# Dense experts of an audio tower: biases added by VectorE with the gates, rows turned back by TensorE transposes

## The chip, the core and the metric

The kernel runs on one core of a Trainium2 chip. The metric is the device time of one execution in microseconds (us). Five engines work side by side and meet only through semaphores: TensorE (PE in the profile; its weight loads are listed apart, as PEld), VectorE (DVE), ScalarE (ACT), GpSimd (POOL) and SyncE (SP), which here only issues DMAs. Differences of 0.2%, about 5 us, are what a measurement of this kernel can tell from no change.

## The reference

Sixteen sequences of 375 frames with 128 features go through a convolution over time (371 frames are left), and two layers of attention and experts. The change lies in the last block, where every token of a sequence goes through all eight experts and the results are mixed by a softmax gate:

```python
gate = jax.nn.softmax(y @ gate_W + gate_b, axis=-1)
hid = jax.nn.gelu(jnp.einsum('bnd,edf->bnef', y, W1) + b1)
eo = jnp.einsum('bnef,efd->bned', hid, W2) + b2
out = jnp.einsum('bned,bne->bnd', eo, gate)
...
h = h + _L1_ffn_ref(...)
```

Here d = 128, f = 512 and e = 8. The bias `b2` of each expert is multiplied by that expert's gate, so the sum over experts of gate times `b2` has to reach the output in some way.

## The kernel before

The program is a row of phases with a barrier between them. The last phase is the dense experts, some 530 us of the whole, and only it and three lines that prepare it are touched.

In this phase the activations lie transposed: 128 features on the partitions, the 371 tokens of one sequence along the free axis. One step `n` is one expert `e` of one sequence `seq`; there are 16 x 8 = 128 steps. All f32 products are made as three f16 products of high and low halves.

- PE, `up(n)` (lines 1854 to 1856): for each of four chunks `c` of 128 hidden features three products of 371 columns into PSUM bank `c`. Then `down_to(n - 1)` (lines 1866 to 1869): twelve products of 371 columns into bank 4 or 5.
- ACT (line 1904): four Gelus per step, with the first bias, from PSUM to `hid` in SBUF as f32.
- DVE, per step: for two chunks at a time a cast to f16 (`hid_hi`, line 1928) and a subtraction (`hid_lo`, line 1930), for step n + 1, twice; then the product of `down_to(n)`'s PSUM with the gates of the expert, `gated` (line 1939). The gates lie in `gateB`, which a DMA has spread over all 128 partitions.
- POOL (lines 1954 and 1957): copies `gated` of the first expert into `acc` and adds that of the others to it, one operation per step, as soon as `gated` is there.
- PE, `rows_out(seq)` (lines 1875 to 1884), once per sequence, after `down_to` of step 8 seq + 9: for each of three tiles of tokens two f32 products into one place of bank 6 or 7. The first (line 1882) is `gateT` (8 x tokens) with `b2` (8 x 128), the biases weighted by the gates; the second (line 1883) is `acc` with the identity, which turns the tile from features x tokens to tokens x features. An f32 product is issued as two instructions in each of which weights are loaded.
- DVE, `add_rows(seq)` (line 1915): after the next `gated`, three additions of these rows to `h_all`; SP then stores them (line 1831).

The order on each engine is that of its loop; there is no scheduler in this phase. PE runs `up(n)`, `down_to(n - 1)` and, where due, `rows_out`, without an interruption that the code asks for; a step is 24 products. DVE runs its five operations a step in the same fixed order. SP issues for each sequence three stores and then four loads: `yT_hi`, `yT_lo`, `gateB` (1,484 KB) and `gateT` (11.6 KB), each behind the semaphore of the buffer that it fills.

In the profile the digits of names are left out: `s_m_b` is `b1` or `b2` of the second layer, `s_arena` is the area in which nearly all buffers lie, `bank` is PSUM, `s_c_ident` is the identity.

Of the kernel before, what the change touches and what calls it, by code (L numbers as in the profile page):

```python
# [15 lines left out]
P = 128  # L16
# [255 lines left out]
def tower(nc, w, out):  # L272
    with ExitStack() as ctx:
# [3 lines left out]
        def signal(name):  # L277
            return ctx.enter_context(nc.semaphore(name))
# [197 lines left out]
        for q in SLOTS:  # L476
            d = Dense()
            halves.append(d)
            at = 0
            arena = slots[q].arena  # L480
            d.gateB = arena[:, at:at + E * T].rearrange("p (e n) -> p e n", e=E)
            at += E * T
            d.hid = arena[:, at:at + FC * T].rearrange("p (c n) -> p c n", c=FC)
            at += FC * T
            d.hid_hi, d.hid_lo = (arena[:, a:a + FC * TP // 2].bitcast(F16).rearrange("p (c n) -> p c n", c=FC)[:, :, 0:T]
                                  for a in (at, at + FC * TP // 2))
            at += FC * TP
            d.yT_hi, d.yT_lo = (arena[:, a:a + TP // 2].bitcast(F16)[:, 0:T] for a in (at, at + TP // 2))
            at += TP
            d.gated, d.acc = arena[:, at:at + T], arena[:, at + T:at + 2 * T]  # L490
            at += 2 * T
            d.gateT = arena[0:E, at:at + T]
            at += T
            assert at <= ARENA
        for d in halves:
            q = halves.index(d)
            d.y_loaded, d.gateB_loaded, d.gateT_loaded = (signal(f"{n}_loaded{q}") for n in ("yT", "gateB", "gateT"))

        def flat(x):
            k = len(x.shape)  # L500
# [67 lines left out]
        def tile(t):  # L568
            return slice(P * t, P * (t + 1))
# [1235 lines left out]
        with nc.Block() as block:  # L1805
# [6 lines left out]
            @block.sync  # L1812
            def _(sp):
                def fetch(seq):
                    d = halves[seq % 2]
                    if seq >= 2:
                        sp.wait_ge(s["hid_psum"], FC * E * (seq - 1))
                    sp.dma_start(d.yT_hi, yT_hi_all[seq]).then_inc(d.y_loaded, 16)  # L1818
                    sp.dma_start(d.yT_lo, yT_lo_all[seq]).then_inc(d.y_loaded, 16)
                    if seq >= 2:  # L1820
                        sp.wait_ge(s["gated"], E * (seq - 1))
                    sp.dma_start(flat(d.gateB), gateT_all[seq].rearrange("e n -> (e n)").partition_broadcast(P))\
                        .then_inc(d.gateB_loaded, 16)
                    if seq >= 2:
                        sp.wait_ge(s["out_psum"], seq - 1)
                    sp.dma_start(d.gateT, gateT_all[seq]).then_inc(d.gateT_loaded, 16)

                def store(seq):
                    sp.wait_ge(s["h_ready"], seq + 1)
                    for t in range(NT):  # L1830
                        sp.dma_start(out[seq, P * t:P * t + ROWS[t], :], h_all[0:ROWS[t], seq, t, :]).then_inc(s["h_stored"], 16)

                fetch(0)
                fetch(1)
                for seq in range(B):
                    store(seq)
                    if seq + 2 < B:
                        fetch(seq + 2)
                sp.wait_ge(s["h_stored"], 16 * NT * B)

            @block.tensor
            def _(pe):
                mm = nc.tensor.matmul

                def up(n):
                    seq, e = divmod(n, E)
                    d = halves[seq % 2]
                    if e == 0:
                        pe.wait_ge(d.y_loaded, 32 * (seq // 2 + 1))
                    for c in range(FC):  # L1850
                        if n:
                            pe.wait_ge(s["gelu_done"], FC * (n - 1) + c + 1)
                        to = hid_bank(n, c)
                        mm(to, up_hi[:, e, tile(c)], d.yT_hi, start=True, stop=False)  # L1854
                        mm(to, up_hi[:, e, tile(c)], d.yT_lo, start=False, stop=False)  # L1855
                        mm(to, up_lo[:, e, tile(c)], d.yT_hi, start=False, stop=True).then_inc(s["hid_psum"], 1)  # L1856

                def down_to(n):
                    e = n % E
                    d = halves[n % 2]  # L1860
                    if n >= 2:
                        pe.wait_ge(s["gated"], n - 1)
                    to = bank[:, 4 + n % 2, 0:T]
                    for c in range(FC):
                        pe.wait_ge(s["hid_hi"], 2 * n + c // 2 + 1)
                        mm(to, down_hi[:, e, c, :], d.hid_hi[:, c, :], start=c == 0, stop=False)  # L1866
                        mm(to, down_lo[:, e, c, :], d.hid_hi[:, c, :], start=False, stop=False)  # L1867
                        pe.wait_ge(s["hid_lo"], 2 * n + c // 2 + 1)
                        i = mm(to, down_hi[:, e, c, :], d.hid_lo[:, c, :], start=False, stop=c == FC - 1)  # L1869
                    i.then_inc(s["down_psum"], 1)  # L1870

                def rows_out(seq):

                    d = halves[seq % 2]
                    pe.wait_ge(d.gateT_loaded, 16 * (seq // 2 + 1))
                    pe.wait_ge(s["summed"], E * (seq + 1))
                    if seq >= 2:
                        pe.wait_ge(s["h_ready"], seq - 1)
                    for t in range(NT):
                        to = bank[0:ROWS[t], 6 + seq % 2, tile(t)]  # L1880
                        at = slice(P * t, P * t + ROWS[t])
                        mm(to, d.gateT[:, at], res["m1_b2"][:], start=True, stop=False)  # L1882
                        i = mm(to, d.acc[:, at], ident[:], start=False, stop=True)  # L1883
                    i.then_inc(s["out_psum"], 1)

                LAG = 3
                for n in range(N + LAG):
                    if n < N:
                        up(n)
                    if 1 <= n <= N:  # L1890
                        down_to(n - 1)
                    if n >= E + LAG - 1 and (n - LAG + 1) % E == 0:
                        rows_out((n - LAG + 1) // E - 1)
# [14 lines left out]
            def _(dve):  # L1908
# [11 lines left out]
                for n in range(-1, N + LAG):  # L1920
                    if n + 1 < N:
                        d = halves[(n + 1) % 2]
                        for c in range(0, FC, 2):
                            some = slice(c, c + 2)
                            dve.wait_ge(s["gelu_done"], FC * (n + 1) + c + 2)
                            if n >= 1 and c == 0:
                                dve.wait_ge(s["down_psum"], n)
                            v.tensor_copy(d.hid_hi[:, some, :], d.hid[:, some, :]).then_inc(s["hid_hi"], 1)  # L1928
                            dve.wait_ge(s["hid_hi"], 2 * (n + 1) + c // 2 + 1)
                            v.tensor_tensor(d.hid_lo[:, some, :], d.hid[:, some, :], d.hid_hi[:, some, :], ALU.subtract)\  # L1930
                                .then_inc(s["hid_lo"], 1)
                    if 0 <= n < N:
                        seq, e = divmod(n, E)
                        if e == 0:
                            dve.wait_ge(halves[seq % 2].gateB_loaded, 16 * (seq // 2 + 1))
                        dve.wait_ge(s["down_psum"], n + 1)
                        if n >= 2:
                            dve.wait_ge(s["summed"], n - 1)
                        v.tensor_tensor(halves[n % 2].gated, bank[:, 4 + n % 2, 0:T], halves[seq % 2].gateB[:, e, :], ALU.mult)\  # L1939
                            .then_inc(s["gated"], 1)  # L1940
                    if n >= E + LAG - 1 and (n - LAG + 1) % E == 0:
                        add_rows((n - LAG + 1) // E - 1)

# [17 lines left out]
def layout(i):  # L1961
# [20 lines left out]
    for pre, src, wg, bg in (("m0_", "L0_ffn_", "Ws", "bs"), ("m1_", "L1_ffn_", "gate_W", "gate_b")):  # L1982
        w[pre + "Wg"] = a(f[src + wg])
        w[pre + "bg"] = twice(f[src + bg])
        w[pre + "W1"] = a(f[src + "W1"].transpose(1, 0, 2))
        w[pre + "b1"] = a(f[src + "b1"].reshape(E, FC, P).transpose(2, 0, 1))
        w[pre + "W2"] = a(f[src + "W2"].reshape(E, FC, P, C).transpose(2, 0, 1, 3))
        w[pre + "b2"] = a(f[src + "b2"])

    w["m0_b12"] = rows_of(np.concatenate([f["L0_ffn_b1"], f["L0_ffn_b2"]], 1), 2)  # L1990
    del w["m0_b1"], w["m0_b2"]
# [34 lines left out]
```

## Time and profile before

| what | value |
|---|---|
| median of 3 runs | 2525.73 us (2525.12 to 2527.98) |
| the profiled execution | 2529.46 us |
| its span, first to last instruction | 2527.7 us |
| PE, DVE, ACT, POOL busy over the span | 88%, 62%, 44%, 16% |
| granted TensorE clock, mean | 0.895 |

The profiled execution is 3.73 us above the median; 1.8 us of it lie outside the span. Busy shares over the whole span mix phases that have different limits. The rows below are from the last phase (about 1,992 us to the end), except where a row of an earlier phase is the nearest one to an operation that the change brings in. A row of the timeline gives the start in us, the length in us, the engine, the line, the operation, its result and operands with shapes, how many are merged in it (x2), and in brackets how long the engine sat idle before it and what released it. PE's lengths overlap, since products are pipelined: their pace is the distance between starts.

### The profile page before, as it was taken

How to read it: one execution, taken by the hardware profiler on the slowest of the kernel's cores; microseconds unless marked ns; L12 is line 12 of the kernel's file. 1: busy time of each engine (PE TensorE's matmuls, PEld its weight loads, DVE VectorE, ACT ScalarE, POOL GpSimd, SP SyncE). 2: the span in 40 equal slices, each digit the busy share in tenths (PEclk: the TensorE clock that was granted, in tenths of full speed). 3: DMA queues.
4: the chain of work that ended last, by engine and by line, in shares of the span. 5: the costliest groups of instructions: out<-in, count | busy, mean ns of one | idle time of the engine just before them, and what ended most of it. 6: DMA issues, size and time to landing. Idle time of an engine off the chain costs nothing. (4 is left out here: it accounts for less than half of the span.)

```text
span 2527.7 us, 36695 instructions
## 1 busy us (share of the span) xinstructions
PE 2232.6 (88%) x13376; PEld 1396.6 (55%) x13376; DVE 1576.7 (62%) x3383; ACT 1105.8 (44%) x2321; POOL 395.8 (16%) x463
## 2 busy tenths in 40 slices
PE   5989889888899984997888888888888799999999
PEld 2545445544445543774555655665665466666665
DVE  6364555555555543555465566566655599999997
ACT  4555555444455551333333343334333344444444
POOL 0011111110100000002212223112110122222222
PEclk7988888888888887998798898999998799999999
DMA  4000100010000000111000000000000111111111
GB/s 140 10 24 16 25 21 23 19 53 19 21 21 19 16 16 27 55 52 41 16 11 13 22 23 25 14 11 10 17 14 7 62 59 49 52 56 61 62 62 37
DMA packets 63014, 82.31 MB, mean 33 GB/s; under 512 B 12446, under 2 KB 57174, under 8 KB 60406
## 3 DMA queue, kind: packets, MB, share of 16 engines
q1 hardware_dynamic: 54836, 63.59, 8.6%
q0 software_dynamic: 5168, 14.51, 1.8%
q8 instruction: 109, 1.79, 0.3%
q10 hardware_dynamic: 2834, 1.88, 0.3%
q14 instruction: 67, 0.55, 0.1%
HBM read 50.16 MB, written 13.83 MB: 25 GB/s over the span
## 5 line engine op out<-in xcount | busy, mean ns | idle before, releaser
L1904 ACT ACTIVATE s_arena<-bank,s_m_b 128x371 f32<-128x371 f32 x512 | 254.7, 571 | 266.8 <-PE bank L1856 266.8
L1930 DVE TENSOR_TENSOR s_arena<-s_arena 128x742 f16<-128x742 f32 x256 | 282.7, 1104 | 8.8
L794 PE MATMUL bank<-s_arena,s_V 128*128 128x371 f32 (+1 forms) x768 | 265.7, 481 | 13.8 <-ACT s_arena L920 13.8
L794 PEld LDWEIGHTS bank<-s_arena,s_V 128*128 128x128 f32 (+1 forms) x768 | 140.0, 191 | 97.9 <-issue 29.1
L996 DVE TENSOR_REDUCE s_Mx<-bank 128x2 f32<-128x742 f32 x192 | 172.1, 925 | 25.6 <-PE bank L762 23.6
L1928 DVE CAST s_arena<-s_arena 128x742 f16<-128x742 f32 x256 | 143.2, 559 | 47.7 <-ACT s_arena L1904 47.7
L1854 PE MATMUL bank<-s_arena,s_up_hi 128*128 128x371 f16 x512 | 165.3, 323 | 6.8 <-DMA s_arena<-yT_lo_all 6.8
L1957 POOL TENSOR_TENSOR s_arena<-s_arena 128x371 f32<-128x371 f32 x112 | 113.7, 1015 | 348.7 <-DVE s_arena L1939 348.7
L1855 PE MATMUL bank<-s_arena,s_up_hi 128*128 128x371 f16 x512 | 165.1, 323 | 0.0
L1856 PE MATMUL bank<-s_arena,s_up_lo 128*128 128x371 f16 x512 | 165.1, 323 | 0.0
L762 PE MATMUL bank<-s_arena 64*128 64x371 f16 x384 | 124.4, 426 | 45.4 <-DVE s_Mx L996 42.1
L1869 PE MATMUL bank<-s_arena,s_down 128*128 128x371 f16 x512 | 164.4, 321 | 0.1
L1866 PE MATMUL bank<-s_arena,s_down 128*128 128x371 f16 x512 | 164.4, 321 | 0.0
L1867 PE MATMUL bank<-s_arena,s_down 128*128 128x371 f16 x512 | 164.4, 321 | 0.0
L1783 POOL TENSOR_TENSOR s_rstd<-s_ve,s_power 128x3 f32<-128x3 f32 (+1 forms) x48 | 64.9, 1352 | 602.9 <-DVE s_ve L1611 457.7
L909 ACT ACTIVATE s_arena<-bank 128x371 f32<-128x371 f32 x384 | 156.1, 480 | 5.2 <-PE bank L785 2.8
L1059 POOL TENSOR_TENSOR s_rstd<-s_ve,s_power 128x3 f32<-128x3 f32 x32 | 27.9, 871 | 723.5 <-DVE s_ve L964 723.5
L784 PE MATMUL bank<-s_arena 128*128 128x371 f16 x384 | 125.1, 327 | 6.2 <-ACT s_arena L896 6.2
L884 ACT ACTIVATE s_arena<-bank 64x384 f16<-64x384 f32 x256 | 124.2, 485 | 10.7 <-PE bank L685 6.2
L785 PE MATMUL bank<-s_arena,s_KB 73*128 73x371 f16 x384 | 125.1, 326 | 0.0
L1519 ACT ACTIVATE s_arena<-bank 128x512 f32<-128x512 f32 x96 | 57.3, 597 | 134.7 <-PE bank L1365 134.3
L1375 PEld LDWEIGHTS bank<-s_arena 128*64 128x64 f32 x1536 | 100.6, 143 | 24.8 <-issue 17.3
(300 smaller groups left out, 4762.7 us busy)
## 6 DMA issues: line engine op xcount, KB each, us to landing
s_arena<-gateT_all SPq DMA_DIRECT2D x16, 1484.0 KB, 6.6
s_arena<-s_arena SPq DMA_DIRECT2D x160, 96.0 KB, 2.1
s_down<-in_m_W POOLq DMA_DIRECT2D x3, 2048.0 KB, 8.0
s_arena<-sorted_x SPq DMA_DIRECT2D x54, 64.0 KB, 1.8
sorted_y<-s_arena SPq DMA_DIRECT2D x54, 64.0 KB, 1.5
s_rows_in<-in_x SPq DMA_DIRECT2D x14, 187.5 KB, 2.4
s_h0T<-s_arena SPq DMA_DIRECT2D x128, 1.5 KB
s_Wo<-in_m_W POOLq DMA_DIRECT2D x8, 256.0 KB, 3.1
```

What stands on the lines that cost most here:

```text
L794: n = mm(bank[:, z.b + 3, 0:T], z.V[0:ROWS[k], k, hd // 2, D0 * (hd % 2):D0 * (hd % 2) + 2 * D0], z.P[0:ROWS[k], hd % 2, k, :], start=k == ...
L909: fn(z.P[:, i % 2, t, :], bank[:, z.b + t, 0:T], ACT.Exp, scale=ROOT).then_inc(s["exp_done"], 1)
L996: v.tensor_reduce(z.Mx[:, 2 * i:2 * i + 2], bank[:, b:b + 2, 0:T], AX, ALU.max)\
L1854: mm(to, up_hi[:, e, tile(c)], d.yT_hi, start=True, stop=False)
L1855: mm(to, up_hi[:, e, tile(c)], d.yT_lo, start=False, stop=False)
L1856: mm(to, up_lo[:, e, tile(c)], d.yT_hi, start=False, stop=True).then_inc(s["hid_psum"], 1)
L1866: mm(to, down_hi[:, e, c, :], d.hid_hi[:, c, :], start=c == 0, stop=False)
L1867: mm(to, down_lo[:, e, c, :], d.hid_hi[:, c, :], start=False, stop=False)
L1869: i = mm(to, down_hi[:, e, c, :], d.hid_lo[:, c, :], start=False, stop=c == FC - 1)
L1904: nc.scalar.activation(d.hid[:, c, :], hid_bank(n, c), ACT.Gelu_apprx_tanh, bias=res["m1_b1"][:, e, c:c + 1]).then_inc(s["gelu_done"], 1)
L1928: v.tensor_copy(d.hid_hi[:, some, :], d.hid[:, some, :]).then_inc(s["hid_hi"], 1)
L1930: v.tensor_tensor(d.hid_lo[:, some, :], d.hid[:, some, :], d.hid_hi[:, some, :], ALU.subtract)\
```

## The change

The biases `b2` are laid out with features on the partitions (128 x 8, one column per expert; before: 8 x 128). DVE's product of `down_to`'s result with the gates becomes one operation that first adds the expert's column of `b2` and then multiplies by the gates. So `acc` holds the biases already, and `rows_out` is left with turning three tiles: three transposes take the place of six f32 products. The buffer `gateT`, its DMA, its semaphores and PE's wait for it go.

```diff
-            d.gateT = arena[0:E, at:at + T]
-            at += T
...
-            d.y_loaded, d.gateB_loaded, d.gateT_loaded = (signal(f"{n}_loaded{q}") for n in ("yT", "gateB", "gateT"))
+            d.y_loaded, d.gateB_loaded = (signal(f"{n}_loaded{q}") for n in ("yT", "gateB"))
...
-                    if seq >= 2:
-                        sp.wait_ge(s["out_psum"], seq - 1)
-                    sp.dma_start(d.gateT, gateT_all[seq]).then_inc(d.gateT_loaded, 16)
...
-                mm = nc.tensor.matmul
+                mm, tr = nc.tensor.matmul, nc.tensor.transpose
...
-                    pe.wait_ge(d.gateT_loaded, 16 * (seq // 2 + 1))
                     pe.wait_ge(s["summed"], E * (seq + 1))
                     if seq >= 2:
                         pe.wait_ge(s["h_ready"], seq - 1)
                     for t in range(NT):
-                        to = bank[0:ROWS[t], 6 + seq % 2, tile(t)]
-                        at = slice(P * t, P * t + ROWS[t])
-                        mm(to, d.gateT[:, at], res["m1_b2"][:], start=True, stop=False)
-                        i = mm(to, d.acc[:, at], ident[:], start=False, stop=True)
+                        i = tr(bank[0:ROWS[t], 6 + seq % 2, tile(t)], d.acc[:, P * t:P * t + ROWS[t]], ident[:])
                     i.then_inc(s["out_psum"], 1)
...
-                        v.tensor_tensor(halves[n % 2].gated, bank[:, 4 + n % 2, 0:T], halves[seq % 2].gateB[:, e, :], ALU.mult)\
-                            .then_inc(s["gated"], 1)
+                        v.scalar_tensor_tensor(halves[n % 2].gated, bank[:, 4 + n % 2, 0:T], res["m1_b2"][:, e:e + 1],
+                                               halves[seq % 2].gateB[:, e, :], ALU.add, ALU.mult).then_inc(s["gated"], 1)
...
-        w[pre + "b2"] = a(f[src + "b2"])
+        w[pre + "b2"] = a(f[src + "b2"].T)
```

On PE the last products of a `down_to`, the first `rows_out` and the start of the next `up` stand like this before (line 1869 ends `down_to`, 1882 has the biases, 1883 the identity, 1854 begins `up`):

```order
L1869 MATMUL bank<-s_arena,s_down 128x371 [waits experts_hid_lo]
L1882 MATMUL bank<-s_m_b,s_arena 128x128 [waits experts_summed,gateT_loaded0]
L1883 MATMUL bank<-s_c_ident,s_arena 128x128
L1882 MATMUL bank<-s_m_b,s_arena 128x128
L1883 MATMUL bank<-s_c_ident,s_arena 128x128
L1882 MATMUL bank<-s_m_b,s_arena 115x128
L1883 MATMUL bank<-s_c_ident,s_arena 115x128
L1854 MATMUL bank<-s_arena,s_up_hi 128x371 [waits experts_gelu_done]
```

And like this with the change, whose lines are numbered a little lower (1864 ends `down_to`, 1874 has the transposes, 1849 begins `up`):

```order
L1864 MATMUL bank<-s_arena,s_down 128x371 [waits experts_hid_lo]
L1874 MATMUL bank<-s_c_ident,s_arena 128x128 [waits experts_summed]
L1874 MATMUL bank<-s_c_ident,s_arena 128x128
L1874 MATMUL bank<-s_c_ident,s_arena 115x128
L1849 MATMUL bank<-s_arena,s_up_hi 128x371 [waits experts_gelu_done]
```

The place of `rows_out` among the steps stays; six products have become three transposes, and one wait of three (two for the first sequences) is gone. The order on DVE, ACT, POOL and SP is the same but for the new operation on DVE and the 16 loads that SP no longer issues.

## Rows read from the trace of the kernel before

**Rows 1.** The page, first line: the span.

```profile
span 2527.7 us, 36695 instructions
```

**Rows 2.** Windows; length, busy us (instructions) per engine, granted clock, DMA share, GB/s.

```profile
core 0: us, PE busy (x) PEld busy (x) DVE busy (x) ACT busy (x) POOL busy (x), PEclk, DMA share, GB/s
1006.00:1134.00 128.00, 126.98 (x946) 102.92 (x945) 66.63 (x156) 45.76 (x104) 0.00 (x0) 1.00 0.18 52
2069.90:2102.60 32.70, 32.70 (x206) 20.44 (x204) 29.66 (x44) 15.90 (x32) 7.86 (x8) 1.00 0.19 60
```

**Rows 3.** Timeline of PE around the first rows_out, and the second.

```profile
2036.63 0.32 PE L1869 MATMUL bank<-s_arena,s_down 128*128 128x371 f16 x1
2036.88 0.48 PE L1882 MATMUL bank<-s_m_b,s_arena 8*128 8x128 f32 x2
2037.29 0.49 PE L1883 MATMUL bank<-s_c_ident,s_arena 128*128 128x128 f32 x2
...
2039.26 0.32 PE L1854 MATMUL bank<-s_arena,s_up_hi 128*128 128x371 f16 x1
2039.41 0.32 PE L1855 MATMUL bank<-s_arena,s_up_hi 128*128 128x371 f16 x1
...
2063.82 0.32 PE L1866 MATMUL bank<-s_arena,s_down 128*128 128x371 f16 x1
...
2069.59 0.48 PE L1882 MATMUL bank<-s_m_b,s_arena 8*128 8x128 f32 x2
```

**Rows 4.** Timeline of PE in an earlier phase: four transposes between f16 products.

```profile
1075.97 0.38 PE L1199 MATMUL bank<-s_m_b,s_pick 128*128 128x512 f16 x1
1076.18 0.60 PE L1205 MATMUL bank<-s_c_ident,s_arena 128*128 128x128 f32 x4
1076.62 0.22 PE L1213 MATMUL bank<-s_m_b,s_pick 128*128 128x128 f16 x1
```

**Rows 5.** Timeline of DVE over one sequence, from its gap to the next.

```profile
2038.12 0.54 DVE L1939 TENSOR_TENSOR s_arena<-bank,s_arena 128x371 f32<-128x371 f32 x1
2041.01 0.55 DVE L1928 CAST s_arena<-s_arena 128x742 f16<-128x742 f32 x1 [2.35 <-ACT s_arena L1904]
2041.59 0.93 DVE L1930 TENSOR_TENSOR s_arena<-s_arena 128x742 f16<-128x742 f32 x1
...
2060.04 0.54 DVE L1928 CAST s_arena<-s_arena 128x742 f16<-128x742 f32 x1
2060.61 1.45 DVE L1930 TENSOR_TENSOR s_arena<-s_arena 128x742 f16<-128x742 f32 x1
...
2063.41 0.54 DVE L1939 TENSOR_TENSOR s_arena<-bank,s_arena 128x371 f32<-128x371 f32 x1
2063.86 0.54 DVE L1928 CAST s_arena<-s_arena 128x742 f16<-128x742 f32 x1
...
2070.69 0.54 DVE L1939 TENSOR_TENSOR s_arena<-bank,s_arena 128x371 f32<-128x371 f32 x1
```

**Rows 6.** Timeline of POOL: the addition into acc, in the gap and in a full step.

```profile
2038.73 0.84 POOL L1957 TENSOR_TENSOR s_arena<-s_arena 128x371 f32<-128x371 f32 x1 [2.74 <-DVE s_arena L1939]
...
2060.20 1.07 POOL L1957 TENSOR_TENSOR s_arena<-s_arena 128x371 f32<-128x371 f32 x1 [2.75 <-DVE s_arena L1939]
```

**Rows 7.** DVE groups by line and shape: count | busy us, mean ns | idle before.

```profile
L1637 DVE SCALAR_TENSOR_TENSOR s_arena<-s_arena,s_c_rows,bank 128x384 f16<-128x384 f16 x32 | 18.8, 612 | 12.0 <-ACT s_arena L1502 11.6
L1591 DVE TENSOR_TENSOR s_arena<-bank,s_arena 128x384 f32<-128x384 f32 x32 | 16.8, 551 | 2.1 <-ACT s_arena L1502 2.0
L1735 DVE SCALAR_TENSOR_TENSOR s_h_all<-s_rows_in,s_top_all,s_h_all 128x128 f32<-128x128 f32 x32 | 9.6, 339 | 12.2 <-DMA s_rows_in<-sorted_y,s_place_i 12.2
L1915 DVE TENSOR_TENSOR s_h_all<-bank,s_h_all 128x128 f32<-128x128 f32 x32 | 7.6, 280 | 4.4 <-PE bank L1883 4.4
```

**Rows 8.** Timeline of the end: the last rows_out, its weight loads and the additions behind it.

```profile
2520.03 0.29 PEld L1882 LDWEIGHTS bank<-s_m_b,s_arena 8*128 8x128 f32 x2 [1.95 <-issue]
...
2523.45 0.69 DVE L1915 TENSOR_TENSOR s_h_all<-bank,s_h_all 128x128 f32<-128x128 f32 x3 [4.42 <-PE bank L1883]
```

**Rows 9.** Timeline of the start: DVE's first work that waits for the constants.

```profile
19.57 0.69 DVE L557 TENSOR_TENSOR s_Wq_lo<-s_arena,s_Wq_hi 128x512 f16<-128x512 f32 x1 [16.57 <-DMA s_c_count<-in_c_count]
```

## The prediction

> **What bounds the kernel now.** I read the timeline of the last phase first, since the change lies there alone, then the windows, then the groups of DVE. PE runs a step of 24 products without a gap: starts lie 0.15 to 0.16 us apart [rows 3]. One sequence takes 32.71 us, from the first `rows_out` at 2036.88 to the second at 2069.59 [rows 3], and in such a window PE is busy 32.70 of 32.70 us at a granted clock of 1.00, its upper level of 2.4 GHz [rows 2]. So PE sets the pace, and `rows_out` is paid in full: the last product before it starts at 2036.63, the next ordinary one would follow at 2036.79, and it comes at 2039.26 [rows 3]. That is 2.47 us per sequence. The other 30.24 us are the 192 products of eight steps.
>
> The reader should then look at DVE, which seems to have room (29.66 of 32.70 us busy [rows 2]) and hardly has any. Its starts follow each other without a gap but one: after `gated` at 2038.12 it waits 2.35 us for the Gelus, while PE is in `rows_out` and the first products of the next step [rows 5]. In a full step it is at its limit: 2060.04 to 2063.86, 3.82 us a step [rows 5], against 30.24 / 8 = 3.78 us on PE. It falls behind within a sequence and recovers in the gap. From the first cast at 2041.01 to the last `gated` at 2070.69, plus the 0.45 us that separate a `gated` from the next cast (2063.41 to 2063.86) [rows 5], a sequence is 30.13 us of DVE time. The engine that comes second is 2.6 us behind the first, about as much as the change takes from the first.
>
> **The change part by part.**
>
> *PE, `rows_out`.* Removed: 2.47 us. Added: three f32 transposes with the same identity. The earlier phase has four of them amid f16 products: the first starts at 1076.18, the f16 product behind them at 1076.62 [rows 4], so 0.11 us each, with no gap on either side (a product of 512 columns starts 0.21 us ahead of them, which is its own pace). Three are 0.33 us. Today's entry costs 0.09 us more than the pace (2036.88 against 2036.79 [rows 3]), with three waits ahead of it; I leave it in though one wait goes: 0.42 us. Bounds: 0.33 us if the entry vanishes; 0.82 us if a transpose takes the pace of a pass of today's f32 products (0.41 us per pair of passes, 2036.88 to 2037.29 [rows 3], so 3 x 0.21) with 0.1 us on each side. PE then needs 30.24 + 0.42 = 30.66 us a sequence (30.57 to 31.06).
>
> *DVE, the bias.* 128 times a product of two operands becomes an add and a product with a scalar per partition. The nearest row has one operand in PSUM and a scalar per partition: 612 ns for 384 elements, where the plain product of that shape takes 551 ns [rows 7]. So 0.061 us more each; 128 elements from SBUF against the plain addition from PSUM say the same (339 and 280 ns [rows 7]). Eight make 0.49 us a sequence. Bounds: nothing, if the fetch of the scalar hides behind the operation ahead; twice that, 0.98 us. Below nothing I exclude, since every such row is longer than its plain partner.
>
> The Trainium skill speaks against this operation ("Vector Engine (DVE) Microarchitecture Reference", section "Points that are easy to get wrong"): a scalar-tensor-tensor operation with two SBUF sources that are not bf16 runs at half throughput. By it each operation would take about twice its streaming time if PSUM counted as such a source, the third rival below. The trace doesn't agree: the row with two f32 sources in SBUF has 339 ns for 128 elements and the one with 384 has 612 [rows 7], the same slope as the plain operations.
>
> *DVE and POOL, the gap.* POOL's addition starts 0.1 us after `gated` ends. In a full step it overlaps the subtraction, which then takes 1.45 us instead of 0.93 [rows 5], and POOL itself 1.07 instead of 0.84 [rows 6]. In the step after `rows_out` this collision is missing today: POOL works from 2038.73 to 2039.57 [rows 6], in DVE's gap, and the subtraction at 2041.59 has 0.93 us [rows 5]. PE's saving takes the gap away: the cast that waits until 2041.01 would be ready 2.05 us sooner, at 2038.96; DVE is free at 2038.57 before the change and some ten times 0.061 us later with it, at about 2039.2. So the cast follows `gated` at once, as in a full step, and the collision comes back: 0.52 us a sequence (bounds: 0 and 0.52). I take it whole, as in the full steps. DVE then needs 30.13 + 0.49 + 0.52 = 31.14 us a sequence (30.13 to 31.63).
>
> *What is late next.* 31.14 is more than PE's 30.66, so DVE takes over. PE can run ahead of it at first: the product that needs a step's first f16 halves starts at 2063.82 [rows 3], and they are ready at 2062.06 [rows 5], 1.76 us of margin. At 0.48 us a sequence this is gone after four, and PE then waits for DVE's subtraction. That does not move the end, which the last `gated` sets.
>
> *Edits at nothing.* The waits, the area and the loads of `gateT` go; nothing waited for the loads in the phase, and on SP they stand last, behind a `gateB` load that nobody waits for. `b2` is loaded once at the start in another shape; the work that needs the constants waits for another load, the last one [rows 9], so I give it nothing, with 0.5 us either way. The other two waits of `rows_out` are for POOL's addition two steps earlier and for an old `add_rows`, and stay covered.
>
> *The end.* The last `rows_out` has nothing beside it: from 2520.03 to the additions at 2523.45, 3.42 us [rows 8]. Three transposes take 3 x 0.11 us and the 0.27 us that the last needs to come out (0.60 for four at 0.11 [rows 4]), with a weight load ahead some 0.67 us: 2.75 saved. DVE's six operations after the last but one `rows_out` give back 6 x 0.061 = 0.37, the collision 0.52. That leaves 1.86 us.
>
> **The sum.** Fifteen `rows_out` lie inside the phase: 15 x (32.71 - 31.14) = 23.6 us; with the end 25.4 us. The profiled execution of 2529.46 us (span 2527.7 [rows 1]) becomes 2504.0 us. It lies 3.73 us above the median of the runs, so on the scale of the median, 2525.73, I forecast 2500.3 us.
>
> **The rivals.**
>
> 1. *PE stays the bound.* If the collision doesn't come back, DVE needs 30.62 us and PE's 30.66 set the pace: 15 x 2.05 = 30.8, at the end 2.4: 2492.6 us. For it: the two numbers are close. Against: without the gap the cast stands where it stands in every full step, and there the collision is always seen.
>
> 2. *DVE is heavier than I count.* At twice the surcharge, 0.122 us, DVE needs 31.63 us: 15 x 1.08 = 16.2, the end 1.5: 2508 us. For it: a shape that no row has, PSUM with SBUF in f32 and a scalar. Against: two pairs of rows agree on 0.06.
>
> 3. *The operation runs at half rate, and the kernel gets slower.* The plain rows rise by 271 ns for 256 elements [rows 7], so 371 at half rate cost 0.39 us more. DVE needs 31.14 + 8 x 0.39 = 34.3 us: 15 x 1.6 = 24 us lost, at the end another half us: 2550 us. It decides from a surcharge of (32.71 - 30.65) / 8 = 0.26 us on. Against it are the four rows of [rows 7].
>
> 4. *The transposes cost TensorE its clock.* Were the granted clock to fall at every `rows_out` to 1.2 GHz for one step, each would cost 3.78 us: 15 x 3.78 = 57 us lost against 25 won, 2557 us. The Trainium skill has such a rule ("TensorE: Matmul & The Clock Gate", section "PE-mode transpose"): the full clock does not engage for transposes. In the trace the phase of [rows 4] has such transposes throughout, amid f16 products, at a granted clock of 1.00 [rows 2]; three in 195 instructions are fewer still.
>
> 5. *It doesn't do what it says*: the transposes come at the price of the products, or the entry to f32 weights costs what the six products cost, and nothing is left: 2525 us. The starts in [rows 4] speak against both.
>
> **How the numbers follow.** Forecast (DVE takes over, 2500.3 us, by itself 2496.5 to 2504.5, for 0.03 us in each surcharge or half a collision, 4 us in all): 0.62. Rival 1: 0.22. Rival 2: 0.10. Rivals 3 and 4: 0.02 each, slower. Rival 5: 0.02, half of it within 0.2%, which is about 5 us and what a measurement of this kernel can tell from no change. So faster 0.95, same 0.01, slower 0.04. The range reaches to rival 1 on one side and short of rival 2's end on the other: 2491.5 to 2506.
>
> **What would show it.** In the profile after: three transposes 0.11 us apart in each `rows_out`, and 0.4 us between the ordinary products around them; DVE's new operation at 0.60 us instead of 0.54; no gap on DVE after `rows_out`, and 1.45 us for the first subtraction there; a period of 31.1 us; and, after some sequences, gaps of about half a us per sequence on PE that end with DVE's subtraction. If DVE still waits there for the Gelus, PE stayed the bound and rival 1 holds. If the new operation has 0.66 us or more, DVE's surcharge was too small; at 0.9 us or more, or at a granted clock under 1.00, the sign of the forecast is wrong.

## The result

The changed kernel takes 2498.74 us (median of six runs, 2488.15 to 2507.15), the kernel before 2525.85 us beside it (six runs, 2515.66 to 2532.09). The ratio is 0.990 with a 95% interval of 0.9877 to 0.9924, so the change makes the kernel about 1% faster, 27 us. 2500.3 us were forecast. The interval spans 0.5%: the 0.2% named at the outset can't be told from the whole time of six runs.

Runs of either kernel spread over some 15 to 20 us, and the two profiled executions lie 37 us apart in their spans (2527.7 and 2490.6 us), more than the change can give. Of the six runs of the changed kernel the longer had the lower mean granted clock (0.903 at 2488.15 us, 0.895 at 2507.15 us), while in the last phase it is 1.00 in both profiles. So the rest of the 37 us should lie ahead of that phase, and the start of the phase, the first product of `up`, shows it:

```profile
L1854 PE MATMUL bank<-s_arena,s_up_hi x512: 321/321/519, 1995.2 to 2513.7; 128*128 128x371 f16 x171
```

```profile
L1849 PE MATMUL bank<-s_arena,s_up_hi x512: 320/322/517, 1985.0 to 2477.7; 128*128 128x371 f16 x171
```

These are the views of one line, before and after (durations, then the first and the last start). The phase began at 1995.2 us in the one and at 1985.0 us in the other, 10.2 us apart in work that the change touches only by the load of `b2`. So all comparisons below are of the last phase alone, from this start to the end of the span: 532.5 us before, 505.6 us after, 26.9 us less. A second profile of the changed kernel began the phase 4.6 us later (1989.6) and needed 505.7 us for it.

### The profile page after: what moved, and what is told of

It is laid out like the page before. It is cut to its first block and busy times, and to the rows that moved or that the text cites. A ratio compares the mean times of both kernels' runs of the same rounds, so it can differ in the third digit from the quotient of the medians.

```text
span 2490.6 us, 36389 instructions
## 1 busy us (share of the span) xinstructions
PE 2193.8 (88%) x13232; PEld 1364.1 (55%) x13232; DVE 1588.4 (64%) x3383; ACT 1105.3 (44%) x2321; POOL 397.9 (16%) x463
## 5 line engine op out<-in xcount | busy, mean ns | idle before, releaser
L1921 DVE TENSOR_TENSOR s_arena<-s_arena 128x742 f16<-128x742 f32 x256 | 290.3, 1134 | 8.8
```

## The profile after

Line numbers are those of the changed kernel: 1849 begins `up`, 1864 ends `down_to`, 1874 has the transposes, 1919 and 1921 are DVE's cast and subtraction, 1930 is its new operation, 1948 POOL's addition. First the timeline of PE around the first `rows_out`, which answers to [rows 3]:

```profile
2026.74 0.32 PE L1864 MATMUL bank<-s_arena,s_down 128*128 128x371 f16 x1
2026.90 0.49 PE L1874 MATMUL bank<-s_c_ident,s_arena 128*128 128x128 f32 x3
2027.22 0.32 PE L1849 MATMUL bank<-s_arena,s_up_hi 128*128 128x371 f16 x1
```

The three transposes begin at the ordinary pace (0.16 us after the product ahead) and the next product follows 0.32 us later. Where `rows_out` took 2.47 us it takes 0.32. Next the timeline of DVE, against [rows 5], and of POOL, against [rows 6]:

```profile
2029.23 0.54 DVE L1919 CAST s_arena<-s_arena 128x742 f16<-128x742 f32 x1
2029.81 1.45 DVE L1921 TENSOR_TENSOR s_arena<-s_arena 128x742 f16<-128x742 f32 x1
...
2060.30 0.54 DVE L1919 CAST s_arena<-s_arena 128x742 f16<-128x742 f32 x1
```

```profile
2029.40 1.07 POOL L1948 TENSOR_TENSOR s_arena<-s_arena 128x371 f32<-128x371 f32 x1 [2.80 <-DVE s_arena L1930]
```

This is the step after `rows_out`. The gap of 2.35 us on DVE is gone, POOL's addition now falls on the subtraction there too, and it takes 1.45 us. From the first cast of this sequence to that of the next are 31.07 us. The waits of the whole phase, after and then before:

```profile
PEld bank L1864 <- DVE s_arena L1921: 23.2, 79, 1.3
DVE s_arena L1919 <- ACT s_arena L1895: 10.0, 3, 9.4
```

```profile
DVE s_arena L1928 <- ACT s_arena L1904: 47.7, 18, 10.0
PEld bank L1869 <- DVE s_arena L1930: 0.5, 1, 0.5
```

The columns are who waited for whom, us in total, times, the longest. DVE waited 18 times for the Gelus, about once per sequence; now 3 times (the 9.4 us are the start of the phase). PE's weight loads now wait 79 times for DVE's subtraction, where they waited once. The chain of work that ended last says it shortest, on the two pages, before and after:

```profile
PE 20%; DVE 1%; issue 0%; DMA 0%; SPq 0%; DVEq 0%
```

```profile
DVE 15%; issue 4%; PE 1%; DVEq 0%; DMA 0%; POOLq 0%; POOL 0%; ACT 0%; SPq 0%
```

The phase has gone from PE's chain to DVE's. A window of one sequence late in the phase shows how little this can be seen in busy time, which answers to [rows 2]; PE's lengths overlap, so it counts as busy through its short waits:

```profile
2400.00:2431.06 31.06, 31.06 (x197) 18.66 (x196) 30.51 (x45) 15.89 (x33) 8.03 (x8) 1.00 0.19 62
```

## The experiments

Two theories went to the chip. D: DVE sets the pace of the phase at 31.06 us a sequence, and PE, with 30.57 us of its own, waits for it. P: PE still sets it. Periods below are the distance from the second `rows_out` to the fifteenth, divided by 13; the phase is measured as above.

| kernel | period, us | phase, us |
|---|---|---|
| before | 32.71 | 532.5 |
| changed (two profiles) | 31.02, 31.02 | 505.6, 505.7 |
| e1 plain product | 30.57 | 498.0 |
| e7 constant operand | 30.57 | 498.3 |
| e6 one cast on ScalarE | 30.57 | 497.5 |
| e5 POOL one column | 30.57 | 497.0 |
| e4 transposes twice | 31.00 | 506.2 |
| e4 transposes four times | 31.55 | 513.7 |
| e2 identity products kept | 31.00 | 506.0 |
| e3 transposes alone | 32.28 | 525.6 |
| e8 products of 128 rows | 31.57 | 513.7 |
| e9 products together | 31.57 | 513.9 |

A period of about 31.0 us is a mean of two levels. PE starts with a lead over DVE and runs at its own need until the lead is used up; then it goes at DVE's pace. The changed kernel has 30.57 and 30.62, then 31.05 to 31.06; e4 with two rounds has 30.89 four times and e2 30.90 five times, and both go over to 31.03 to 31.05.

**The changed kernel again**, unedited, beside e6 on one chip.

> The changed kernel once more, beside e6 on the same chip. Theory D (VectorE sets the pace of the last phase): first transposes of two neighbouring rows_out 31.06 us apart from the third sequence on, as in its first profile; the phase from its first up product to the end 505.6 us.

Single periods were 30.57, 30.61, then 31.05 or 31.06 to the end; the time 2496.91 us (six runs, ratio 0.990, 0.986 to 0.994).

**e1 and e7: what DVE's new operation costs.** In e1 the plain product stands again; in e7 the same add and product take a constant from the instruction. Neither adds `b2`.

```diff
-                        v.scalar_tensor_tensor(halves[n % 2].gated, bank[:, 4 + n % 2, 0:T], res["m1_b2"][:, e:e + 1],
-                                               halves[seq % 2].gateB[:, e, :], ALU.add, ALU.mult).then_inc(s["gated"], 1)
+                        v.tensor_tensor(halves[n % 2].gated, bank[:, 4 + n % 2, 0:T], halves[seq % 2].gateB[:, e, :], ALU.mult)\
+                            .then_inc(s["gated"], 1)
```

```diff
-                        v.scalar_tensor_tensor(halves[n % 2].gated, bank[:, 4 + n % 2, 0:T], res["m1_b2"][:, e:e + 1],
+                        v.scalar_tensor_tensor(halves[n % 2].gated, bank[:, 4 + n % 2, 0:T], 0.25,
                                                halves[seq % 2].gateB[:, e, :], ALU.add, ALU.mult).then_inc(s["gated"], 1)
```

> The changed kernel with the plain product with the gates on VectorE, the bias b2 left out. Transposes as in the change. Theory D: each operation 0.54 instead of 0.60 us, VectorE's need 31.06 - 0.49 = 30.57 us, the same as TensorE's own: period 30.6 us, the phase 7 us shorter than that of the changed kernel. Theory P: TensorE's work is the same, period 31.06 us.

> The changed kernel with a constant in the instruction in place of the column of b2 (so a wrong bias): the same add and product on VectorE, no scalar fetched per partition. If the 0.06 us come from fetching the scalar: 0.54 us an operation and a period of 30.6 us, as in e1. If they come from the second arithmetic operation: 0.60 us and 31.06 us.

The group of the operation (count, then busy us and mean ns) in the changed kernel, in e1 and in e7:

```profile
L1930 DVE SCALAR_TENSOR_TENSOR s_arena<-bank,s_m_b,s_arena 128x371 f32<-128x371 f32 x128 | 76.4, 597 | 0.4 <-PE bank L1864 0.4
```

```profile
L1930 DVE TENSOR_TENSOR s_arena<-bank,s_arena 128x371 f32<-128x371 f32 x128 | 68.7, 537 | 0.4 <-PE bank L1864 0.4
```

```profile
L1930 DVE SCALAR_TENSOR_TENSOR s_arena<-bank,s_arena 128x371 f32<-128x371 f32 x128 | 68.7, 537 | 0.4 <-PE bank L1864 0.4
```

The bias costs 60 ns an operation, and the whole of it is the operand that is fetched per partition: with a constant, the same two arithmetic operations take as long as the plain product. Both kernels run at 30.57 us a sequence, PE's own need; the 60 ns, in an operation that lies off PE, cost 7.3 to 7.6 us of the phase. P, which expected no difference, falls here. DVE's own need comes to the same figure in these two (31.06 - 8 x 0.06 = 30.58); that PE alone needs 30.57 is shown by e5 and e6, where DVE has time to spare.

**e4: more work for PE.** The loop over tiles in `rows_out` is run twice; in the second kernel the 2 is a 4.

```diff
-                    for t in range(NT):
+                    for t in list(range(NT)) * 2:
```

> The changed kernel with the three transposes of each rows_out made twice, into the same place. Theory D: TensorE's own need rises by 0.32 to 30.89 us and stays under VectorE's 31.06: period unchanged at 31.06 us, TensorE's waits for VectorE smaller by as much. Theory P: period 31.4 us, 5 us more.

> The same, four times. Theory D: TensorE's own need is 30.57 + 9 x 0.107 = 31.53 us, above VectorE's 31.06: period 31.5 us, 7 us more than the change, not 14. Theory P: 32.0 us, 14 us more. In both the granted clock tells whether twelve transposes in a row cost TensorE its level of 1.00.

Three transposes more are free: the later periods stay at DVE's 31.04, the phase is 0.6 us longer, and PE's waits for DVE shrink from 23.2 us to

```profile
PEld bank L1864 <- DVE s_arena L1921: 8.2, 27, 1.3
```

in the list of waits. Nine more are not: 31.55 us, as D has it. The timeline of PE with twelve in a row:

```profile
2031.41 0.32 PE L1864 MATMUL bank<-s_arena,s_down 128*128 128x371 f16 x1
2031.57 1.47 PE L1874 MATMUL bank<-s_c_ident,s_arena 128*128 128x128 f32 x12
2032.88 0.32 PE L1849 MATMUL bank<-s_arena,s_up_hi 128*128 128x371 f16 x1
```

1.31 us for twelve, 0.11 us each. The granted clock over 300 us of that phase:

```profile
2089.70:2389.70 300.00, 300.00 (x1944) 191.61 (x1943) 285.54 (x411) 150.71 (x305) 73.72 (x77) 1.00 0.18 60
```

It is 1.00, as before and after.

**e5: POOL's additions cut to one column.**

```diff
-                        g.tensor_tensor(d.acc, d.acc, halves[n % 2].gated, ALU.add).then_inc(s["summed"], 1)
+                        g.tensor_tensor(d.acc[:, 0:1], d.acc[:, 0:1], halves[n % 2].gated[:, 0:1], ALU.add).then_inc(s["summed"], 1)
```

> The changed kernel with GpSimd's additions cut to one column of 371 (so 7 of 8 experts are left out of the sum but for that column); its copies for the first expert stay. Theory D with the collision: VectorE's first subtraction of a step takes 0.93 instead of 1.45 us everywhere but behind the copy, its need falls by some 3.5 us a sequence to about 27.5, and TensorE's 30.57 us set the pace: period 30.57 us, a gap of about 2 us or more on VectorE per sequence. If the 1.45 us are not GpSimd's doing, the subtraction and the period of 31.06 us stay.

The group of DVE's subtraction in the changed kernel and in e5:

```profile
L1921 DVE TENSOR_TENSOR s_arena<-s_arena 128x742 f16<-128x742 f32 x256 | 290.3, 1134 | 8.8
```

```profile
L1921 DVE TENSOR_TENSOR s_arena<-s_arena 128x742 f16<-128x742 f32 x256 | 239.0, 934 | 8.8
```

51 us of DVE's time in this phase are POOL's doing, 3.2 us a sequence: the two engines hold each other up without any semaphore between these two operations, so "meet only through semaphores", said at the outset, is too strong. Without the 3.2 us PE sets the pace at 30.57 us.

**e6: a version whose last phase beats both.** One of the two casts of a step goes to ScalarE, which has the f32 result at hand.

```diff
...
-                        pe.wait_ge(s["hid_hi"], 2 * n + c // 2 + 1)
+                        pe.wait_ge(s["hid_hi1" if c >= 2 else "hid_hi"], n + 1)
...
+                    act.wait_ge(s["gelu_done"], FC * n + FC)
+                    if n >= 2:
+                        act.wait_ge(s["down_psum"], n - 1)
+                    nc.scalar.activation(d.hid_hi[:, 2:4, :], d.hid[:, 2:4, :], ACT.Copy).then_inc(s["hid_hi1"], 1)
...
-                            v.tensor_copy(d.hid_hi[:, some, :], d.hid[:, some, :]).then_inc(s["hid_hi"], 1)
-                            dve.wait_ge(s["hid_hi"], 2 * (n + 1) + c // 2 + 1)
+                            if c == 0:
+                                v.tensor_copy(d.hid_hi[:, some, :], d.hid[:, some, :]).then_inc(s["hid_hi"], 1)
+                            dve.wait_ge(s["hid_hi1" if c else "hid_hi"], n + 2)
```

> The changed kernel with one of VectorE's two casts per step moved to ScalarE, which stands idle for nearly half of the phase. Theory D: VectorE's need falls by 8 x 0.57 us a sequence, to about 26.5 us, and TensorE with its own 30.57 us (192 products and three transposes, nothing waited for) sets the pace: period 30.57 instead of 31.06 us, 15 x 0.49 = 7.3 us less in the phase, TensorE's waits for VectorE's subtraction gone. Theory P (TensorE already sets the pace, and its short waits for VectorE only shift work that would be late anyway): period 31.06 us, no gain. Theory A (ScalarE becomes the next bound, four Gelus and a cast of 742 elements, some 2.0 + 0.8 us a step against 3.78): would show as a period above 31.06 us.

ScalarE's new group, DVE's subtraction, and a window of 300 us of the phase:

```profile
L1900 ACT ACTIVATE s_arena<-s_arena 128x742 f16<-128x742 f32 x128 | 105.6, 825 | 4.0
```

```profile
L1926 DVE TENSOR_TENSOR s_arena<-s_arena 128x742 f16<-128x742 f32 x256 | 239.2, 935 | 20.5 <-ACT s_arena L1900 12.5
```

```profile
2093.90:2393.90 300.00, 300.00 (x1916) 187.94 (x1914) 252.78 (x345) 221.26 (x394) 62.93 (x79) 1.00 0.20 65
```

Period 30.57 us, phase 497.5 us, 8.1 to 8.2 us under the changed kernel (7.3 expected), with PE waiting for nobody in the steady part. DVE gained more than the cast, since its subtraction takes 935 ns in the mean, as in e5: POOL's addition now falls on DVE's wait and on the cast that is left (0.86 instead of 0.54 us, as at 2202.01 us of this trace). ScalarE is busy for 221 of 300 us, so theory A is out. The time of the whole is 2494.93 us (six runs, ratio to before 0.9882, 0.9844 to 0.992) against 2496.91 us beside it: the spread of the phases ahead covers a difference of 0.3%, and only the phase shows the gain.

**e2 and e3: each half of the change alone.** e2 has the biases on DVE and keeps the products with the identity; e3 has transposes, and keeps the products of gates with biases, into columns that nobody reads.

e2, from the changed kernel:

```diff
-                        i = tr(bank[0:ROWS[t], 6 + seq % 2, tile(t)], d.acc[:, P * t:P * t + ROWS[t]], ident[:])
+                        i = mm(bank[0:ROWS[t], 6 + seq % 2, tile(t)], d.acc[:, P * t:P * t + ROWS[t]], ident[:], start=True, stop=True)
```

e3, from the kernel before:

```diff
-                        mm(to, d.gateT[:, at], res["m1_b2"][:], start=True, stop=False)
-                        i = mm(to, d.acc[:, at], ident[:], start=False, stop=True)
+                        mm(bank[0:ROWS[t], 6 + seq % 2, NT * P:NT * P + P], d.gateT[:, at], res["m1_b2"][:], start=True, stop=True)
+                        i = nc.tensor.transpose(to, d.acc[:, at], ident[:])
```

> The change without its transposes: VectorE adds the biases, rows are still turned by three f32 products with the identity (six passes). Theory D: TensorE's own need is 30.24 + 6 x 0.207 = 31.5 us, above VectorE's 31.06, so TensorE sets the pace again: period 31.5 to 31.6 us, half a us of gap on VectorE after each rows_out, 15 x 0.5 = 7 us more than the change and some 17 us less than before. Theory P (TensorE's path is 31.06 us with the transposes): six passes for three transposes add 0.92 us, period 32.0 us, 14 us more than the change.

> The kernel before with transposes in place of the identity products, VectorE's product as it was; the bias products are still made, into unused columns, and their result is not added (the bias b2 is left out). Theory D: TensorE needs 30.24 + 0.32 + 3 x 0.41 + 0.1 of entry = 31.9 us, VectorE 30.6, so TensorE sets the pace: period 31.9 us, a gap on VectorE of over 1 us. Theory P: 31.06 + 1.24 = 32.3 us.

Neither came as expected. e2, put at 31.5 us a sequence, has 31.00 and a phase of 506.0 us: **the biases alone bring all of the gain, the transposes nothing, as long as DVE sets the pace.** (Its time: 2497.22 us, four runs, ratio 0.9901, 0.9882 to 0.9921.) e3 was put at 31.9 by D; its 32.28 us are the figure that P gave, but not for P's reason. Its timeline of PE, after e2's:

```profile
2030.99 0.32 PE L1864 MATMUL bank<-s_arena,s_down 128*128 128x371 f16 x1
...
2031.15 0.83 PE L1874 MATMUL bank<-s_c_ident,s_arena 128*128 128x128 f32 x6
...
2031.81 0.32 PE L1849 MATMUL bank<-s_arena,s_up_hi 128*128 128x371 f16 x1
...
2062.05 0.83 PE L1874 MATMUL bank<-s_c_ident,s_arena 128*128 128x128 f32 x6
...
2433.93 0.82 PE L1874 MATMUL bank<-s_c_ident,s_arena 128*128 128x128 f32 x6
...
2464.99 0.83 PE L1874 MATMUL bank<-s_c_ident,s_arena 128*128 128x128 f32 x6
```

```profile
2031.01 0.32 PE L1869 MATMUL bank<-s_arena,s_down 128*128 128x371 f16 x1
2031.26 0.48 PE L1882 MATMUL bank<-s_m_b,s_arena 8*128 8x128 f32 x2
2031.67 0.33 PE L1883 MATMUL bank<-s_c_ident,s_arena 128*128 128x128 f32 x1
2031.93 0.48 PE L1882 MATMUL bank<-s_m_b,s_arena 8*128 8x128 f32 x2
...
2033.21 0.32 PE L1854 MATMUL bank<-s_arena,s_up_hi 128*128 128x371 f16 x1
```

In e2 six passes of f32 products with the identity take 0.66 us, 0.11 us a pass and no entry. That is half of the 0.207 us a pass that I had read from [rows 3], and PE's need is 30.24 + 0.66 = 30.90, under DVE's 31.06. The first period shows the 30.90 (2031.15 to 2062.05), the fourteenth DVE's 31.06 (2433.93 to 2464.99). To PE the transposes are worth 0.33 us a sequence (30.90 against 30.57), which counts only where PE sets the pace, as in e6. In e3 the products with 8-row weights still take 0.41 us and each transpose behind them 0.26 instead of 0.11: 2.04 us in all, and 30.24 + 2.04 = 32.28 us is the period, PE's own. So D stands and its price for these products was wrong. What was it that cost 2.47 us?

**e8 and e9: where the 2.47 us came from.** e8 is the kernel before with a second identity product in place of the bias product; e9 is e3 with its three bias products first, then the transposes.

```diff
-                        mm(to, d.gateT[:, at], res["m1_b2"][:], start=True, stop=False)
+                        mm(to, d.acc[:, at], ident[:], start=True, stop=False)
```

e9, against e3:

```diff
                     for t in range(NT):
-                        to = bank[0:ROWS[t], 6 + seq % 2, tile(t)]
                         at = slice(P * t, P * t + ROWS[t])
                         mm(bank[0:ROWS[t], 6 + seq % 2, NT * P:NT * P + P], d.gateT[:, at], res["m1_b2"][:], start=True, stop=True)
-                        i = nc.tensor.transpose(to, d.acc[:, at], ident[:])
+                    for t in range(NT):
+                        to = bank[0:ROWS[t], 6 + seq % 2, tile(t)]
+                        i = nc.tensor.transpose(to, d.acc[:, P * t:P * t + ROWS[t]], ident[:])
```

> The kernel before, with the first of the two products of a tile (gates with biases, 8 rows in the weights) replaced by a second product of acc with the identity (128 rows): the bias is left out and the sum doubled, but passes, accumulation into one place, waits and places are those of before. If the 0.207 us a pass of before come from weights of 8 rows taking turns with weights of 128: 12 passes at 0.11 us as in the run with identity products alone, a rows_out of 1.4 us and a period of 31.65 us. If they come from two products into one place of PSUM: 0.207 us a pass, 2.47 us and 32.71 us.

> The run with transposes alone, its three products with 8-row weights one after the other and then the three transposes (the bias is left out, as there). If the cost lies in the turn from 8 rows to 128 and back: two turns instead of six, six passes at about 0.11 us and a rows_out of about 1.3 us, period 31.5 us. If it lies in each product with 8 rows: as in that run, 2.0 us and 32.28 us.

PE's timeline in e8 and then in e9:

```profile
2029.67 0.32 PE L1869 MATMUL bank<-s_arena,s_down 128*128 128x371 f16 x1
2029.83 0.39 PE L1882 MATMUL bank<-s_c_ident,s_arena 128*128 128x128 f32 x2
2030.05 0.39 PE L1883 MATMUL bank<-s_c_ident,s_arena 128*128 128x128 f32 x2
...
2031.15 0.32 PE L1854 MATMUL bank<-s_arena,s_up_hi 128*128 128x371 f16 x1
```

```profile
2030.50 0.32 PE L1869 MATMUL bank<-s_arena,s_down 128*128 128x371 f16 x1
2030.75 0.92 PE L1881 MATMUL bank<-s_m_b,s_arena 8*128 8x128 f32 x6
2031.61 0.55 PE L1884 MATMUL bank<-s_c_ident,s_arena 128*128 128x128 f32 x3
2031.99 0.32 PE L1854 MATMUL bank<-s_arena,s_up_hi 128*128 128x371 f16 x1
```

In e8 the same twelve passes, two products into each place, with the same three waits ahead, take 1.32 us instead of 2.47. So neither f32, nor accumulation, nor the waits were the price, but the 8 rows of the weights (and of the operand that streams past them, which has as many; no run parts the two). In e9 six passes with 8 rows and three transposes take 1.33 us (from 2030.66, the pace, to 2031.99) where the same nine took 2.04 us in turns. So an 8-row product among its like is not dear either; the turn between weights of 8 rows and of 128 is. e9 has two turns, e3 six: 0.71 us for four is 0.18 us a turn. With it the kernel before adds up: twelve passes, 1.32 us, and six turns, 1.08, make 2.40 against 2.47 measured. The waits of the kernel before, three, stand ahead of e8 too, whose entry costs nothing; the 0.09 us of entry in [rows 3] and in e9 belong to a turn as well. PE's weight loads show what a turn is, in the kernel before and then in e8:

```profile
2036.47 0.10 PEld L1869 LDWEIGHTS bank<-s_arena,s_down 128*128 128x128 f16 x1
2036.88 0.29 PEld L1882 LDWEIGHTS bank<-s_m_b,s_arena 8*128 8x128 f32 x2 [0.31 <-issue]
```

```profile
2029.51 0.10 PEld L1869 LDWEIGHTS bank<-s_arena,s_down 128*128 128x128 f16 x1
2029.67 0.35 PEld L1882 LDWEIGHTS bank<-s_c_ident,s_arena 128*128 128x128 f32 x2
```

In e8 the load starts with the product ahead (2029.67) and is hidden behind it. In the kernel before the load of 8 rows starts 0.25 us after the product ahead (2036.88 against 2036.63 [rows 3]), so it is not hidden. Why the engine holds it back no run shows.

## Why the prediction was right, and where its steps were off

*The bound changes hands.* Right, and this was the term that mattered. Predicted: PE 30.66, DVE 31.14 us a sequence. Measured: 30.57 (e5, e6) and 31.07 (DVE's starts after). Rival 1, with PE still at the pace, would have been 30.66; e1, e5, e6 and e7 come to PE's own 30.57 by taking load off DVE, in three different ways.

*The surcharge of DVE's operation.* 61 ns predicted from [rows 7], 60 measured, and e7 tells what it is for. The Trainium skill's rule that an operation of this kind halves its rate with two sources that are not bf16 in SBUF ("Vector Engine (DVE) Microarchitecture Reference", "Points that are easy to get wrong") does not show with one of them in PSUM: 597 against 537 ns. That rival is out, and so is rival 2, which needed 0.66 us.

*The collision.* Right: 1.45 us in the first subtraction after `rows_out`. e5 shows that POOL's addition is its cause: without it the subtraction's mean falls from 1134 to 934 ns.

*The transposes.* 0.42 us predicted, 0.32 measured: the entry of 0.09 us, left in as the price of waits, was that of a turn of the weights and went with the 8-row products. The clock stayed at 1.00 with three and with twelve transposes in a row, so rival 4 is out. The Trainium skill has it that the full clock does not engage for transposes ("TensorE: Matmul & The Clock Gate", "PE-mode transpose"); among products it was not lost to them here.

*The waits of PE.* Predicted after four sequences; they came after two (periods of 30.57, 30.62, then 31.05). The margin of 1.76 us was misread: it set the end of a step's first subtraction (2062.06) against the product that needs only the cast (2063.82). PE waits at line 1864, for a subtraction, and the tightest place is the second one of a step. It changed nothing at the end, which DVE sets from the first sequences on.

*The sum.* Predicted 25.4 us, measured 26.9 in the phase. The first and the last `gated`, before and after, stand in the rows of their line (durations, then the first and the last start):

```profile
L1939 DVE TENSOR_TENSOR s_arena<-bank,s_arena x128: 535/536/545, 2004.0 to 2518.5; 128x371 f32<-128x371 f32 x128
```

```profile
L1930 DVE SCALAR_TENSOR_TENSOR s_arena<-bank,s_m_b,s_arena x128: 595/597/604, 1993.8 to 2484.2; 128x371 f32<-128x371 f32 x128
```

Between them 514.5 us became 490.4, which is 24.1 less, where the sum has 23.6 - 0.37 - 0.52 = 22.7. Behind the last `gated` 9.2 us became 6.4, which is 2.8 less, as in the sum (2.75). So the end was right, and the term that was off is DVE's need: 31.14 us a sequence against 31.06, which is 1.2 of the 1.4 us that the sequences gave more. The transposes of the end, with POOL's wait ahead and the additions behind:

```profile
2485.82 0.55 PE L1874 MATMUL bank<-s_c_ident,s_arena 128*128 128x128 f32 x3 [1.62 <-POOL s_arena L1948]
```

```profile
2486.41 0.69 DVE L1906 TENSOR_TENSOR s_h_all<-bank,s_h_all 128x128 f32<-128x128 f32 x3 [1.56 <-PE bank L1874]
```

0.59 us where [rows 8] had 3.42, a little better than the 0.67 predicted.

*What the prediction had wrong without a loss.* It read 0.207 us as what a pass of an f32 product costs, for its upper bound of the transposes; the same price, taken into the expectation of e2, gave the transposes a share of the gain that they don't have. The sum came out because what was removed was read as a whole (2.47 us) and what was added was read from a row of its own kind. Had the change been e2 alone, the same reading would have missed by some 7 us, as the expectation of e2 did.

## What to carry to other kernels

When a change takes time from the engine that sets the pace, work out what the second engine needs, gaps and collisions included, before the gain is counted: here 2.15 us a sequence were taken from PE and 1.64 arrived. A duration read amid a mixture (two kinds of products in turns) is the price of the mixture, and a part of it must not be given to one of the two; change the order or one operand to separate them. And once the second engine binds, 60 ns in an operation of it count 128 times, so look for work that a third engine, idle for half of the time, can take.

## What the runs showed of the hardware that was not expected

- Turning from matmul weights of 8 rows to weights of 128 rows, or back, costs about 0.18 us on TensorE (e9 against e3), in f32 passes that cost 0.11 us each when their like stands ahead (e2, e8). With such turns around each of six products, `rows_out` took 2.47 us; with 128 rows in all of them 1.32. At the first turn of a `rows_out` the weight load starts 0.25 us after the product ahead (before); where there is no turn it starts with that product (e8).
- An f32 product of 128 columns with 128-row weights keeps a pace of 0.11 us a pass, the same as an f32 transpose (e2, e4); a product is recorded as two passes (x6 for three in e2), a transpose as one (x3 for three).
- On VectorE the add ahead of a product is free here, and a scalar per partition costs 60 ns at 371 elements (597 against 537 ns, e7). The pairs of [rows 7] differ by 59 ns at 128 and 61 ns at 384 elements, but their two operations differ in more than the scalar.
- The total of PE's weight-load waits (23.2 us) is far more than what PE lost to them: 13 periods of 31.02 instead of 30.57 us are 5.9 us. So most of such a wait should lie beside a product that PE was still busy with.
